# GpSimd copies the gather indices of the second layer itself, and TensorE sums nodes first in its turn

### Which function is being tuned?

```python
h = jnp.maximum(_layernorm(x, axis=-1), 0.0)
...
neigh = jax.ops.segment_sum(h[src], dst, num_segments=n)
z = (1.0 + EPS_GIN) * h + neigh
z = jnp.maximum(z @ W1 + b1, 0.0) @ W2 + b2
...
z = (z - mean) * jax.lax.rsqrt(var + BN_EPS) * gamma + beta
z = jnp.maximum(z, 0.0)
```

### What was edited?

GpSimd's `gather` copies the nine indices of its block and waits for its own copy; VectorE's `index` stage goes. TensorE's order in a step becomes `sum_nodes`, `first`, `second`. The wait for the block's earlier gathers, which guards the index tile, moves to GpSimd with the copy.

```diff
+        COPIED = 9
...
                         def gather(b, q, turn):
-                            hold(pool, index_ready, b + 1, passed_pool)
+                            wait_from(pool, gather_done[q], 16 * CT * turn, passed_pool)
                             wait_from(pool, nodes_summed, b - RING + 1, passed_pool)
                             wait_from(pool, matched, b - RING + 1, passed_pool)
-                            for c in range(CT):
-                                pool.indirect_dma_start(
...
+                            for n in range(CT // COPIED):
+                                nc.gpsimd.tensor_copy(index_i[q][:, n * COPIED:(n + 1) * COPIED],
+                                                      far_src[:, bass.ds(b * CT + n * COPIED, COPIED)]).then_inc(index_ready, 1)
+                                hold(pool, index_ready, CT // COPIED * b + n + 1, passed_pool)
+                                for c in range(n * COPIED, (n + 1) * COPIED):
+                                    pool.indirect_dma_start(
...
-                        def index(b, q, turn):
-                            wait_from(dve, gather_done[q], 16 * CT * turn)
-                            V.tensor_copy(index_i[q][:, :], far_src[:, bass.ds(b * CT, CT)]).then_inc(index_ready, 1)
-
...
-                        rounds(dve, [(0, index), (2, one_hot), (3, pairs), (3, match), (5, stats)], BLOCKS)
+                        rounds(dve, [(2, one_hot), (3, pairs), (3, match), (5, stats)], BLOCKS)
...
-                        rounds(pe, [(1, first), (2, second), (0, sum_nodes)], BLOCKS)
+                        rounds(pe, [(0, sum_nodes), (1, first), (2, second)], BLOCKS)
```

More of the change, by code:

```diff
@@ L1107, in gather @@
                         def gather(b, q, turn):
-                            hold(pool, index_ready, b + 1, passed_pool)
+                            wait_from(pool, gather_done[q], 16 * CT * turn, passed_pool)
                             wait_from(pool, nodes_summed, b - RING + 1, passed_pool)
                             wait_from(pool, matched, b - RING + 1, passed_pool)
-                            for c in range(CT):
-                                pool.indirect_dma_start(
-                                    gathered[q][:, c * MW:(c + 1) * MW], None, h1_t,
-                                    bass.IndirectOffsetOnAxis(ap=index_i[q][:, c:c + 1], axis=0))\
-                                    .then_inc(gather_done[q], 16)
+                            for n in range(CT // COPIED):
[4 more added lines that the diff above has]
+                                    pool.indirect_dma_start(
+                                        gathered[q][:, c * MW:(c + 1) * MW], None, h1_t,
+                                        bass.IndirectOffsetOnAxis(ap=index_i[q][:, c:c + 1], axis=0))\
+                                        .then_inc(gather_done[q], 16)
                         rounds(pool, [(0, gather)], BLOCKS)
```

### What does the profiler show before the change?

How to read it: one execution, slowest core, us unless ns; L and a number is a source line. 1 busy time by engine, 2 the same in 40 slices (tenths; PEclk the granted TensorE clock), 3 DMA queues, 4 the chain that set the end, 5 groups by cost and what they waited for, 6 DMA issues and landing times. The chain is left out here.

```text
span 2209.4 us, 37024 instructions
## 1 busy us (share of the span) xinstructions
PE 1494.2 (68%) x10067; PEld 1073.5 (49%) x10067; DVE 1076.6 (49%) x3310; ACT 967.3 (44%) x2310; POOL 1052.3 (48%) x1004
## 2 busy tenths in 40 slices
PE   0011139999999999999999996255655555555566
PEld 0011127777777777777777775133323233333344
DVE  6899944454444544454444445133333333333344
ACT  0366656666566666666666664011111111111144
POOL 0699954444344343443434331656655565555500
PEclk9999999999999999999999998677777777677775
DMA  1333333434343343434334343222222222222249
GB/s 29 98 117 128 119 91 87 103 80 107 74 107 86 95 102 80 107 87 94 92 89 108 75 107 74 39 48 50 51 42 48 48 45 48 47 45 46 41 143 323
DMA packets 341012, 187.84 MB, mean 85 GB/s; under 512 B 281563, under 2 KB 307560, under 8 KB 340966
## 3 DMA queue, kind: packets, MB, share of 16 engines
q1 hardware_dynamic: 292388, 129.09, 22.5%
q0 software_dynamic: 28224, 32.57, 8.5%
q10 hardware_dynamic: 20354, 25.65, 3.2%
HBM read 131.42 MB, written 55.79 MB: 85 GB/s over the span
## 5 line engine op out<-in xcount | busy, mean ns | idle before, releaser
L784 POOL DMA_INDIRECT fast_gathered<-h_table,fast_gather_i x441 | 420.8, 954 | 625.4 <-PE bank L928 409.0
L1112 POOL DMA_INDIRECT fast_gathered<-h_neighbours_table,fast_index_i x441 | 423.0, 959 | 326.5 <-issue 228.4
L1020 ACT ACTIVATE fast_h<-bank,b_s 128x384 f32<-128x384 f32 (+1 forms) x490 | 300.8, 622 | 330.3 <-PE bank L939 196.5
L1208 ACT ACTIVATE fast_z_in<-node_sums 128x512 f32<-128x512 f32 x49 | 29.3, 597 | 637.4 <-DMA h_table<-prep_normed 621.4
L1193 PE MATMUL bank<-fast_z_in,gw_s 128*128 128x512 f32 x98 | 97.6, 1098 | 298.4 <-ACT fast_z_in L1208 171.9
L1027 ACT ACTIVATE fast_h<-fast_h 128x384 f32<-128x384 f32 (+1 forms) x490 | 273.8, 559 | 0.0
L816 DVE TENSOR_TENSOR fast_message<-bank,b_s 128x192 f32<-128x192 f32 x147 | 52.5, 357 | 437.8 <-PE bank L974 294.9
L1162 DVE BATCH_NORM_STATS2 z_stats<-z_t (+1 forms) x48 | 33.3, 694 | 400.3 <-ACT z_t L1219 290.1
L953 PE MATMUL bank<-fast_h,w_s 128*128 128x384 f32 (+1 forms) x490 | 223.0, 537 | 0.5 <-ACT fast_h L1027 0.5
L928 PE MATMUL bank<-fast_dst_hot,fast_own_rows 128*64 128x128 f32 x1568 | 203.3, 278 | 0.0
L989 PE MATMUL node_sums<-fast_message,fast_hot 128*128 128x80 f32 x1568 | 202.0, 278 | 0.0
(11 more groups left out here) (231 smaller groups left out, 2873.3 us busy)
## 6 DMA issues: line engine op xcount, KB each, us to landing
fast_local<-local_rows SPq DMA_DIRECT2D x49, 576.0 KB
h_neighbours_table<-fast_h_rows SPq DMA_DIRECT2D x49, 320.0 KB
fast_self_rows<-h_neighbours_table SPq DMA_DIRECT2D x49, 320.0 KB
h_table<-prep_normed ACTq DMA_DIRECT2D x49, 256.0 KB, 2.3
fast_own_rows<-h_table SPq DMA_DIRECT2D x49, 256.0 KB
x_plus_h<-fast_x SPq DMA_DIRECT2D x49, 256.0 KB
finish_resid<-x_plus_h SPq DMA_DIRECT2D x49, 256.0 KB
prep_xin<-in_x SPq DMA_DIRECT2D x48, 256.0 KB
```

The costliest lines, as they stand in the source:

```text
L784: pool.indirect_dma_start(gathered[slot][:, j * D:(j + 1) * D], None, h0_t, bass.IndirectOffsetOnAxis(ap=gather_i[q][:, n:n + 1], axis=0))\
L1020: A(to[at][:, 0:w], psum[:, 0:w], ACT.Exp, bias=b_s[:, :]).then_inc(done, 1)
L1112: pool.indirect_dma_start(gathered[q][:, c * MW:(c + 1) * MW], None, h1_t, bass.IndirectOffsetOnAxis(ap=index_i[q][:, c:c + 1], axis=0))\
```

### How fast was the old version?

| | before |
|---|---|
| time, median of 3 runs | 2215.23 us (2206.49 to 2216.25) |
| time of the profiled execution | 2211.46 us |
| its span in the trace | 2209.4 us |
| TensorE busy | 1494.2 us (68%) |
| VectorE busy | 1076.6 us (49%) |
| GpSimd busy | 1052.3 us (48%) |
| ScalarE busy | 967.3 us (44%) |
| granted TensorE clock, mean | 0.883 |
| second layer's gathers, GpSimd | 441, 423.0 us |

### What was expected?

GpSimd's gathers were taken to bound the second layer's edge stage: 11.3 us issuing plus a 3.7 us wait a block. Winning 1.7 us over 45 blocks, about 77 us, takes 2215 to 2138 us, range 2085 to 2200.

### What happened to the run time?

Change in run time: -2.6%.

| | before | after |
|---|---|---|
| time, median | 2211.56 us (4 runs, 2206.49 to 2216.25) | 2151.32 us (4 runs, 2150.01 to 2163.05) |
| ratio | | 0.974, 95% interval 0.970 to 0.978 |
| time of the profiled execution, its span | 2211.46, 2209.4 us | 2151.61, 2150.0 us |
| granted TensorE clock, mean | 0.883 | 0.883 |
| second layer's gathers, first start to last start | 711.4 us (1375.86 to 2087.24) | 664.6 us (1373.21 to 2037.79) |

The change makes the kernel 2.6% faster. The last two lines say where in the span of 59.4 us less: the gathers begin 2.7 us earlier, run 46.8 us shorter (0.96 us for each of 49 blocks), and what follows the last gather is 10.0 us shorter.

The account below looks back on a forecast made before the run.

Parts of the forecast that it names:

- The path over the index copy: Second layer's edge stage: VectorE's index copy, queued behind products and statistics, holds the first gather back about 3.7 us after the sums.
- the estimated 0.7 to 1.5 us: Estimated cost of GpSimd's own copy of nine indices and its semaphore, between the sums' end and the first gather.
- strongest way to a slower kernel: Sums' end stays bound to the gathers, GpSimd's copy and wait cost 4 us: 0.3 us a block more, 2229 us; slower 0.10.
- The gain per block: Time won per block of second-layer gathers by taking VectorE out of the hand-over: 1.7 us, over 45 blocks.
- a full gain: Upper case: with VectorE out of the way to the first gather, 2.2 to 3 us a block are given back.
- the tied case: Lower case: sums still end near a gather's landing, blocks wait some 2 us beyond issuing, about 1.2 us a block is won.
- the price of the old path: Delay of the first gather by VectorE's index copy, read at one hand-over: about 3.7 us a block.
- the tie: While gathers run, the sums end long after their last recorded matmul, near a gather's landing; if kept, some 2 us wait remains.
- TensorE's order: TensorE sums before its products, so the take-in leaves its turn; it has room at 6.68 us a block without gathers; no gain given.
- The 77 us forecast: Total gain forecast for the kernel: 1.7 us a block over 45 blocks, from 2215 to 2138 us.

### Why the prediction came out, and which terms were off

**The main cause.** The kernel got faster mainly because the gathers of a block no longer stand behind VectorE's statistics: at one hand-over from the take-in of the sums to the first gather it was 3.71 us and is 1.31 us, and the gathers of the whole layer run 664.6 us instead of 711.4 us. Another 10.0 us come behind the last gather, from TensorE's new order. With the index copy moved alone, and TensorE's order kept, the kernel took 2175.3 us against 2203.0 us; with TensorE's order changed alone, 2188.4 us. Those two are ratios of 0.988 and 0.992, which multiply to 0.980; both together measured 0.974. The times alone do not show that each half helps the other, as the intervals meet (0.986 times 0.990 is 0.975, and 0.974 reaches up to 0.978) and the sessions differ. The traces point to it: the gathers' run shrank by 29.5 us and by 6.1 us with one half each, and by 46.8 us with both.

**The path over the index copy: right, as a path.** The prediction read off one hand-over that the index copy came 2.5 us after the sums' end, behind a product, its result and the statistics, and that the first gather followed over a microsecond later. The trace after shows that path gone, and GpSimd's own copy costing 0.19 us and 0.81 us until the gather, in the estimated 0.7 to 1.5 us, for which the prediction had no row. Its strongest way to a slower kernel, a copy and wait of 4 us, did not come.

**The gain per block: mis-sized.** The sum took 1.7 us a block, between a full gain of 2.2 to 3 us and the 1.2 us that would be left if the end of the sums stayed tied to the gathers. Measured were 46.8 us / 49 = 0.96 us a block, a little under the tied case. Two things made it smaller.

First, the price of the old path was read off one hand-over, 3.7 us, and taken for every block. That GpSimd's mean idle time between blocks was about 3.7 us too (3.6 us when the 367 gathers of that window are counted as 40.8 blocks and not as 40) is chance. At that hand-over GpSimd stood idle for 6.28 us, 2.57 us up to the take-in and 3.71 us behind it. At the one before it the kernel before shows:

```profile
1805.88 0.60 ACT L1208 ACTIVATE fast_z_in<-node_sums 128x512 f32<-128x512 f32 x1 [10.49 <-DMA h_table<-prep_normed]
...
1808.43 0.16 DVE L1123 COPY fast_index_i<-far_src 128x9 int32 x1
...
1809.72 0.94 POOL L1112 DMA_INDIRECT fast_gathered<-h_neighbours_table,fast_index_i  x1 [1.37 <-issue]
```

Here too the first gather comes 3.84 us after the take-in, but GpSimd is busy with the block before for most of that, and only 1.37 us stand as idle time. Most hand-overs are of these two kinds, in turn. Over the 9th to the 46th block, GpSimd's idle time between blocks is 1.08 us ahead of the take-in and 2.69 us behind it in the kernel before, 1.44 and 1.22 us in the kernel after. So the old path was worth 2.69 us a block and not 3.7 us, and the change gave back 1.47 us of it.

Second, the tie stayed: GpSimd now comes to the wait for a free ring slot sooner, and 0.36 us a block of the gain went there. With the copy moved alone every block in the middle of the stage shows it: the last matmul of the sums ends at 1809.06, GpSimd finishes its gathers at 1812.43, and the sums are taken in only at 1814.24, as the gathers' last packets are through. With the gathers left out, the take-in follows the last matmul by 0.04 us and a block takes 5.92 us, so the hold on the end of the sums comes with the gathers; whether with their issuing or with their packets, no run tells.

**TensorE's order: its worth left out of the sum.** The prediction said only that the take-in leaves TensorE's turn and that TensorE has room, and gave it no time. While gathers run that is nearly so: with the order changed alone the gathers' run shrank by 6.1 us. But when the last gather starts, four blocks of sums are still to be taken in. The first two of them, in the kernel before (last gather at 2087.24) and in the kernel after (2037.79):

```profile
2091.76 0.60 ACT L1208 ACTIVATE fast_z_in<-node_sums 128x512 f32<-128x512 f32 x1 [15.95 <-DMA h_table<-prep_normed]
...
2100.64 0.60 ACT L1208 ACTIVATE fast_z_in<-node_sums 128x512 f32<-128x512 f32 x1 [6.82 <-PE node_sums L1183]
```

```profile
2038.15 0.60 ACT L1210 ACTIVATE fast_z_in<-node_sums 128x512 f32<-128x512 f32 x1 [7.80 <-DMA h_table<-prep_normed]
...
2041.84 0.60 ACT L1210 ACTIVATE fast_z_in<-node_sums 128x512 f32<-128x512 f32 x1
```

Of the 10.0 us won behind the last gather, 4.2 us lie ahead of the first take-in, 5.2 us between the first and the second, and only 0.6 us in the two blocks after them, where the pace went from 6.68 us to 5.92 us once it was steady. The old order began the next sums only behind the products of the block just taken in, at 2096.12; in the new one they ended at 2041.8, ready for the second take-in. With the order changed alone only three blocks were left, and what follows the last gather was 15.1 us shorter. The 77 us forecast (1.7 us over 45 blocks) and the 60 us measured are close in part by luck: the 10.0 us left out made good a part of the gain per block that was too large.

**Why both together may do more.** In the old order TensorE could sum the next block only after ScalarE had taken in the last one and a product had been made of it. With the copy alone, 2.10 us of idle time stood ahead of each copy (79.8 us over 38 blocks). In the new order the sums of two blocks can be through in one stretch without the hold, so GpSimd often has a slot for two blocks of gathers in a row, and the wait falls to 1.71 us a block. This last reading is from the traces; no run was made for it alone.

### What carries over to other kernels?

When an engine that only issues transfers waits at each turn for a small operation of a busy engine, let it do that operation itself: here a copy of 128x9 numbers brought the time from the freed slot to the first gather from 3.7 us to 1.3 us. Then ask what it will wait for next: the freed time first goes into the next wait in line (here the ring slot), so count a gain only down to that one; count a path only where the engine stands idle for it, over several turns and not over one; and count the tail of the stage, where another engine sets the pace, by itself. A wait whose named releaser ended long before is worth a run without the suspected traffic.

### What was not expected of the hardware?

While gathers follow one another, other engines begin to start instructions only each 0.7 or 1.4 us, after 7 to 10 us of gathers in the kernel after (gathers from 1835.33, wide gaps from 1842.9; from 1807.98, gaps from 1817.6), and it ends as the gathers' packets run out: TensorE's weight loads and matmuls at 1825.87, 1826.59, 1827.31 and 1828.01, VectorE's operations at 1858.10, 1858.82 and 1859.56. It need not hit both engines at once: in between, TensorE's loads and matmuls start at 1858.27, 1858.81 and 1859.23, about 0.5 us apart. Signals are late too, by 5.2 us with nine gathers in a row (the copy moved alone) and by 18.3 us with eighteen (the order changed alone). The end of the gathers is not always what lets a signal through: in the kernel before, sums that end in the record at 1802.85 are taken in 3.0 us later, at 1805.88, while GpSimd issues gathers up to 1808.35. Without gathers neither is seen. What in the path of the gathers does this was not settled, and no run shows whether the recording of the trace has a part in it; the own loads of the blocks are not it, as the stretches stay without them. Nor is it the fetching of instructions: from 1600 to 2000 us the queues' view of the kernel after has packets of the gathers and of the own loads only, and none of the instruction queues.

TensorE's clock follows the hold. In the run with the copy alone the windows view shows the 5.6 us ahead of a take-in and the 4.5 us after it:

```profile
1808.60:1814.20 5.60, 0.46 (x4) 0.14 (x2) 0.00 (x0) 0.00 (x0) 2.91 (x4) 0.84 0.16 29
1814.20:1818.70 4.50, 3.81 (x5) 1.27 (x6) 2.51 (x9) 2.06 (x4) 2.71 (x4) 0.50 0.48 90
```

After the idle stretch (0.46 us busy) the products run at a granted clock of 0.50, the lower level of 1.2 GHz, and the first of them takes 2.07 us; in the run without gathers, at 1.00 (2.4 GHz), the same product takes 1.13 us. The Trainium skill ("TensorE: Matmul & The Clock Gate", "What's actually happening") says that the array falls to 1.2 GHz when it idles and returns to 2.4 GHz when kept busy; the trace agrees. The low clock follows the hold here and does not set the pace of the gathers: even so the sums are through at 1809.06, 3.4 us before GpSimd finishes its gathers.
